# Graph network kernel: the second half of the middle written out, the first layer's result kept in SBUF

### What does this kernel compute?

```python
def reference(x, src, dst, edge_attr, ...):            # 6250 nodes, 100000 edges, 256 features, f32
    h = relu(layernorm(x))
    agg = zeros_like(x).at[src].add(edge_attr)          # layer 0: sums of edge rows
    w = softmax(sum(q * k) / sqrt(32)); attn = w * v    # q from h, k and v from u
    h = relu(concat([h, agg, attn @ Wo.T + bo]) @ W1.T + b1)
    x = x + (h @ W2.T + b2)                             # the first layer's result, x1
    h = relu(layernorm(x))                              # second half of the middle from here
    ht = relu(h @ lW1 + lb1)
    msg = sigmoid(exp(w_param) * ht[src] + b_param)     # a table g of sigmoids, gathered by src
    fsum = segment_sum(msg, dst)                        # layer 1: sums of gathered rows
    s = clip(fsum, 1e-6, 0.9999999)
    c = (log(s / (1 - s)) - b_param) / exp(w_param)
    bundle = concat([ht, c]) @ Wn + bn
    return x + (h + relu(bundle / norm(bundle)))
```

### What was edited?

The loops of the middle become straight code in Python order, chunk after chunk, with two-deep or five-deep buffer waits that go by the chunk's number. The result x1 is written over the chunk's own sums in `agg` rather than in a ring slot, and is neither stored to nor loaded from DRAM. GpSimd adds h to it there, the store of y0 reads it there, and GpSimd clears each chunk once that store has landed. What is left out of the diff are the same rewritings of loop into straight code.

```diff
--- before
+++ after
@@ SyncE
-            def x1_store(i, q, last):
-                hold(sp, s_x1, i * CHB + q + 3)
-                hold(sp, s_bn, i * CHB + q + 1)
-                sp.dma_start(x1_dram[...], slot2k(ring, q)).then_inc(s_xs[q], 16)
...
-            def x1_load(i, q, last, ahead=0):
-                hold(sp, s_ys[q], 16 * i + 16 * ahead + 16)
-                sp.dma_start(slot2k(ring, q), x1_dram[...]).then_inc(s_yl[q], 16)
...
+            def x_chunk(n):
+                q = n % CHB
+                if n >= CHB:
+                    sp.wait_ge(s_x1, n - CHB + 1)
+                sp.dma_start(pre[:, n * CH:(n + 1) * CH], pre_dram[n]).then_inc(s_yl[q], 16)
+                x_rows(n)
+            def y0_store(n):
+                sp.wait_ge(s_y0, n + 1)
+                sp.dma_start(y0_dram[n], agg[:, n * CH:(n + 1) * CH]).then_inc(s_ys[n % CHB], 16)
+            def ht_store(n):
+                sp.wait_ge(s_ht, n + 1)
+                sp.dma_start(ht_dram[n], pre[:, n * CH:(n + 1) * CH]).then_inc(s_hs, 16)
+            def g_store(n):
+                sp.wait_ge(s_gc, n + 1)
+                sp.dma_start(g_chunks[n], slot2k(ring, CHB + n % CHB)...).then_inc(s_gs[n % CHB], 16)
+            for n in range(NW + 3):
+                if n < NW:
+                    y0_store(n)
+                if 1 <= n <= NW:
+                    ht_store(n - 1)
+                if n >= 3:
+                    g_store(n - 3)
@@ GpSimd
-            gp.wait_ge(s_p1, NW)
-            gp.memset(agg[:, :], 0.0).then_inc(s_z2, 1)
-            with gp.Fori(0, CBODIES) as i:
-                for q in range(CHB):
-                    gp.wait_ge(s_h2, i * CHB + q + 1)
-                    gp.tensor_tensor(slot2k(ring, q), slot2k(ring, q), slot2k(ring, CHB + q), ALU.add).then_inc(s_y0, 1)
+            def clear(n):
+                gp.wait_ge(s_ys[n % CHB], 16 * (n // CHB) + 16)
+                gp.memset(agg[:, n * CH:(n + 1) * CH], 0.0).then_inc(s_z2, 1)
+            for n in range(NW):
+                gp.wait_ge(s_h2, n + 1)
+                at = agg[:, n * CH:(n + 1) * CH]
+                gp.tensor_tensor(at, at, slot2k(ring, n % CHB), ALU.add).then_inc(s_y0, 1)
+                if n >= 4:
+                    clear(n - 4)
+            for n in range(NW - 4, NW):
+                clear(n)
@@ ScalarE
-            def norm_relu2(i, q):
-                n = i * CHB + q
-                act.wait_ge(s_yl[q], 16 * CBODIES + 16 * i + 16)
-                hold(act, s_gs[q], 16 * i + 16)
...
+            def norm_relu2(n):
+                if n >= CHB:
+                    act.wait_ge(s_t2, n - CHB + 1)
+                    act.wait_ge(s_y0, n - CHB + 1)
+                for k in range(2 * n, 2 * n + 2):
+                    r = act.activation(slot2k(ring, n % CHB)[...], agg[:, k * D:(k + 1) * D], ACT.Relu, ...)
+                r.then_inc(s_h2, 1)
+            for n in range(3):
+                norm_relu2(n)
+            for n in range(NW):
+                if n + 3 < NW:
+                    norm_relu2(n + 3)
+                ...                                    # sigmoid of chunk n
@@ VectorE
-                dve.tensor_tensor(xq, pt[2 + q % 2][:, :], xq, ALU.add).then_inc(s_x1, 1)
+                dve.tensor_tensor(agg[:, n * CH:(n + 1) * CH], pt[2 + n % 2][:, :], xq, ALU.add).then_inc(s_x1, 1)
...
+            def g_out(n):
+                dve.wait_ge(s_t3, n + 1)
+                if n >= CHB:
+                    dve.wait_ge(s_gs[n % CHB], 16 * (n // CHB))
+                dve.tensor_copy(slot2k(ring, CHB + n % CHB), (pA, pB)[n % 2][:, :]).then_inc(s_gc, 1)
+            h2_out(0)
+            h2_out(1)
+            for n in range(NW):
+                ht_out(n)
+                if n + 2 < NW:
+                    h2_out(n + 2)
+                if n:
+                    g_out(n - 1)
+            g_out(NW - 1)
-            dve.wait_ge(s_z2, 1)
+            dve.wait_ge(s_z2, NW)
@@ TensorE
+            h2_transpose(0)
+            h2_transpose(1)
+            for n in range(NW):
+                ht_product(n)
+                if n + 2 < NW:
+                    h2_transpose(n + 2)
+                if n:
+                    g_transpose(n - 1)
+            g_transpose(NW - 1)
```

More of the change, by code:

```diff
@@ L133, in do @@
         self.sync()
-def hold(eng, sem, value):
-    eng.wait_ge(sem, value)
-    eng.nop(nofuse=True)
 def gnn_program(nc, a, out):
@@ L149, in sem @@
             return ctx.enter_context(nc.semaphore(name))
-        x1_dram = nc.dram_tensor("x1_scratch", (NW, P, CH), F32).ap()
         y0_dram = nc.dram_tensor("y0_scratch", (NW, P, CH), F32).ap()
@@ L330, in gnn_program @@
         s_xl = [sem(f"s_xl{q}") for q in range(CHB)]
-        s_xs = [sem(f"s_xs{q}") for q in range(CHB)]
         s_xb, s_p1, s_t1, s_r, s_p2, s_x1, s_bn = (sem(n) for n in
@@ L517, in _ @@
             sp.wait_ge(s_ps, 16 * NW)
[L518 to L527, removed]
@@ L550, in _ @@
-            streamed(x_chunk, x1_store)
-            def x1_load(i, q, last, ahead=0):
-                hold(sp, s_ys[q], 16 * i + 16 * ahead + 16)
-                sp.dma_start(slot2k(ring, q), x1_dram[bass.ds(i * CHB + (q + ahead * CHB), 1)].rearrange("o p f -> (o p) f")).then_inc(s_yl[q], 16)
-            def y0_g_store(i, q, last):
-                n = i * CHB + q
[L559 to L565, removed]
@@ L567, in _ @@
-            for q in range(CHB):
-                sp.wait_ge(s_xs[q], 16 + 16 * CBODIES)
-            streamed(x1_load, y0_g_store)
+            def x_chunk(n):
[5 more added lines that the diff above has]
+            for n in range(NW):
+                x_chunk(n)
+            def y0_store(n):
+                sp.wait_ge(s_y0, n + 1)
+                sp.dma_start(y0_dram[n], agg[:, n * CH:(n + 1) * CH]).then_inc(s_ys[n % CHB], 16)
@@ new lines, in ht_store @@
+            def ht_store(n):
[3 more added lines that the diff above has]
+                sp.wait_ge(s_gc, n + 1)
+                sp.dma_start(g_chunks[n], slot2k(ring, CHB + n % CHB).rearrange("p (j f) -> p j f", j=2)).then_inc(s_gs[n % CHB], 16)
+            for n in range(NW + 3):
[5 more added lines that the diff above has]
+                    g_store(n - 3)
@@ L659, in _ @@
                 gathers(a["edge_attr"], g)
-            gp.wait_ge(s_p1, NW)
-            gp.memset(agg[:, :], 0.0).then_inc(s_z2, 1)
-            with gp.Fori(0, CBODIES) as i:
-                for q in range(CHB):
-                    gp.wait_ge(s_h2, i * CHB + q + 1)
-                    gp.tensor_tensor(slot2k(ring, q), slot2k(ring, q), slot2k(ring, CHB + q), ALU.add).then_inc(s_y0, 1)
+            def clear(n):
[9 more added lines that the diff above has]
+                clear(n)
             for q in range(CHB):
-                gp.wait_ge(s_ys[q], 16 + 16 * CBODIES)
-                gp.wait_ge(s_gs[q], 16 + 16 * CBODIES)
+                gp.wait_ge(s_gs[q], 16 * CBODIES)
             gp.wait_ge(s_hs, 16 * NW)
@@ L824, in _ @@
                 n -= 2
-                act.wait_ge(s_t1, n + 3)
+                act.wait_ge(s_t1, n + 1)
                 act.activation(slot2k(ring, CHB + n % CHB), pre[:, n * CH:(n + 1) * CH], ACT.Relu).then_inc(s_r, 1)
@@ L830, in _ @@
             act.wait_ge(s_ln, 2)
-            def norm_relu2(i, q):
-                n = i * CHB + q
-                act.wait_ge(s_yl[q], 16 * CBODIES + 16 * i + 16)
-                hold(act, s_gs[q], 16 * i + 16)
[L837 to L840, removed]
-                r.then_inc(s_h2, 1)
@@ L843, in _ @@
[L843 to L857, removed]
@@ L859, in _ @@
-            act.wait_ge(s_t3, 2 + NW)
+            def norm_relu2(n):
[3 more added lines that the diff above has]
+                for k in range(2 * n, 2 * n + 2):
+                    r = act.activation(slot2k(ring, n % CHB)[:, k % 2 * D:(k % 2 + 1) * D], agg[:, k * D:(k + 1) * D],
+                                       ACT.Relu, bias=nmr[:, k:k + 1], scale=rstd[:, k:k + 1])
+                r.then_inc(s_h2, 1)
@@ new lines, in _ @@
+            act.activation(warm, wexp[0:1, 0:1], ACT.Sigmoid)
+            for n in range(3):
[3 more added lines that the diff above has]
+                    norm_relu2(n + 3)
+                act.wait_ge(s_ht, n + 1)
+                if n >= 2:
+                    act.wait_ge(s_t3, n - 1)
+                for m in range(KD):
+                    r = act.activation(slot2k(dist, n % 2)[:, m * WIN:(m + 1) * WIN], pre[:, n * CH + m * WIN:n * CH + (m + 1) * WIN],
+                                       ACT.Sigmoid, bias=vec("bp", m), scale=wexp[:, m:m + 1])
+                r.then_inc(s_sg, 1)
@@ L860, in _ @@
+            act.wait_ge(s_t3, NW)
             stage_onehots(JOBS1 // QUAD, -(-len(ORDER) // QUAD))
@@ L1250, in add_sums @@
                 pc_ = pre[:, n * CH:(n + 1) * CH]
-                dve.tensor_tensor(pc_, pt[n % CHB % 2][:, :], pc_, ALU.add).then_inc(s_t1, 1)
+                dve.tensor_tensor(pc_, pt[n % 2][:, :], pc_, ALU.add).then_inc(s_t1, 1)
```

(107 more changed lines are left out.)

### Where does the old version spend its time?

The page is one execution under the profiler, slowest core; times in us unless marked ns, Lnnn a source line. Parts: engine busy times, 40 slices in busy tenths (PEclk is TensorE's granted clock), DMA queues, the critical chain, the costliest instruction groups (busy, mean ns, idle before and its releaser), DMA issues.

```text
span 2749.1 us, 37581 instructions
## 1 busy us (share of the span) xinstructions
PE 1967.5 (72%) x9329; PEld 1367.5 (50%) x9329; DVE 2030.7 (74%) x6057; ACT 1332.7 (48%) x4292; POOL 1805.9 (66%) x1687
## 2 busy tenths in 40 slices
PE   1459994667777777778977566777777777776785
PEld 0347773454354354355765445535535535544474
DVE  2685545787987997997774588799799799753586
ACT  0124444445645645645235444564564564564554
POOL 1477777777777777773022477777777777777246
PEclk9669995799999999999998768899999899986898
DMA  9888878635633333332656533333333333333243
GB/s 383 243 173 185 186 142 218 151 98 134 152 101 102 104 98 102 102 98 70 219 185 221 167 102 100 104 101 98 102 103 97 102 103 97 103 105 105 81 138 109
DMA packets 181579, 370.26 MB, mean 135 GB/s; under 512 B 32281, under 2 KB 100659, under 8 KB 178818
## 3 DMA queue, kind: packets, MB, share of 16 engines
q0 software_dynamic: 93168, 219.39, 31.7%
q1 hardware_dynamic: 77010, 113.58, 12.9%
q10 hardware_dynamic: 11200, 35.00, 3.3%
HBM read 281.48 MB, written 99.46 MB: 139 GB/s over the span
## 4 chain that ended last, share of the span: by engine, by line
DVE 36%; PE 24%; issue 13%; POOL 9%; DMA 8%; SPq 3%; ACT 3%; DVEq 2%; ACTq 0%; POOLq 0%
PE bank L1392 22%; DVE agg L1155 16%; POOL store L649 7%; DMA store<-g_table,idx_all 4%; DVE oh L1087 3%; DVE hits L1083 3%; DVE cum L1012 3%; DVE cum L1042 2%; DVE store L1079 2%; DMA store<-in_edge_attr,idx_all 2%; DVEq L1147 2%; SPq L451 1%; DVE msk L905 1%; ACT store L717 1%; DVE store L905 1%
## 5 line engine op out<-in xcount | busy, mean ns | idle before, releaser
L1392 PE MATMUL bank<-store,oh 128*128 (+1 forms) x6770 | 1448.5, 360 | 537.5 <-DVE agg L1155 139.2
L1392 PEld LDWEIGHTS bank<-store,oh 128*128 128x128 f32 (+1 forms) x6770 | 941.8, 165 | 1020.0 <-issue 457.4
L1155 DVE TENSOR_TENSOR agg<-bank,agg 128x256 f32 x1845 | 769.0, 417 | 319.9 <-PE bank L1392 242.1
L649 POOL DMA_INDIRECT store<-g_table,idx_all x785 | 778.0, 991 | 255.4 <-issue 168.1
L789 ACT ACTIVATE oh<-dist 128x128 f32<-128x128 f32 x1845 | 534.5, 304 | 821.8 <-PE bank L1392 791.8
L649 POOL DMA_INDIRECT store<-in_edge_attr,idx_all x628 | 635.1, 1011 | 195.0 <-issue 132.8
L781 ACT ACTIVATE dist<-iota,nloc_all 128x128 f32<-128x128 f32 x1845 | 582.6, 386 | 68.9 <-DVE nloc_all L1127 68.1
L623 POOL DMA_INDIRECT agg_copy<-agg x160 | 255.4, 1596 | 165.8 <-ACT agg L744 73.3
L1087 DVE TENSOR_TENSOR oh<-hits,v 125x512 f16<-125x512 f16 x720 | 285.7, 420 | 7.3 <-DVE nmr L993 0.2
L1079 DVE TENSOR_TENSOR store<-iota,ttab 125x628 f16<-125x628 f16 x360 | 172.0, 478 | 71.1 <-PE bank L1392 70.5
L1392 PE MATMUL bank<-agg 128*128 128x256 f32 (+2 forms) x480 | 125.5, 416 | 101.3 <-issue 55.9
(11 more groups left out here) (196 smaller groups left out, 1467.7 us busy)
## 6 DMA issues: line engine op xcount, KB each, us to landing
agg_copy<-store ACTq DMA_DIRECT2D x4, 6400.0 KB, 35.8
agg<-in_edge_attr SPq DMA_DIRECT2D x39, 512.0 KB, 5.1
store<-in_x SPq DMA_DIRECT2D x72, 256.0 KB, 4.8
agg_copy<-agg_copy POOLq DMA_DIRECT2D x16, 800.0 KB, 7.1
store<-g_table,idx_all POOLq DMA_INDIRECT x785
store<-in_edge_attr,idx_all POOLq DMA_INDIRECT x628
pre_scratch<-store SPq DMA_DIRECT2D x25, 256.0 KB, 5.3
agg<-agg_copy SPq DMA_DIRECT2D x25, 256.0 KB, 7.9
```

Of the source, the lines that this page charges most:

```text
L649: gp.indirect_dma_start(out=store[:, at % RING * D:(at % RING + 1) * D], out_offset=None, in_=table_dram, in_offset=bass.IndirectOffsetOnA ...
L1155: dve.tensor_tensor(to, pt[n % TB][:, 0:D], to, ALU.add).wait_op(s_mm, n + 1, "sem-ge").then_inc(s_acc, 1)
L1392: return pe.matmul(o, l, r, start=start, stop=stop, skip_group_check=skip)
```

### What were the times without the change?

| what | before |
|---|---|
| time, median of three runs | 2751.17 us |
| profiled execution, span | 2749.1 us |
| TensorE matmul busy | 1967.5 us, 72% |
| VectorE busy | 2030.7 us, 74% |
| ScalarE busy | 1332.7 us, 48% |
| GpSimd busy | 1805.9 us, 66% |
| HBM read, written | 281.48 MB, 99.46 MB |

### Faster or slower?

Run time went down by 2.3%.

The changed kernel takes 2688.94 us (median of four runs, 2686.17 to 2693.51 us), against 2752.8 us before (2750.54 to 2756.52 us, four runs). The ratio is 0.9773, with a 95% interval from 0.9759 to 0.9788: 63.9 us less. The direction is the one predicted.

A forecast was written before the change was run, and what follows sets the result against it. The prediction took the second half to be bound by five draining bodies, each waiting for x1's load. Savings of 39 us there, 4 us between the halves and 5 us in the first half made 48 us: 2703 us, range 2690 to 2720 us.

The forecast's parts named there:

- The second half is bounded by its drains and by the load of x1; without them TensorE's pace holds: Second half: each body of five drains, then waits 3.83 or 3.80 us for x1; without that, products follow 2.60 us apart.
- 2.9 us a chunk and 4 us for the ends, 39 us less: Second half: 73 us of chunks plus 4 us for filling and last store, 77 us instead of 116.6 us.
- The estimate of 340 GB/s for full queues: Second half: from 63% busy at 214 GB/s, queues could move about 340 GB/s, 2.3 us a chunk for the stores.
- 4 us from the memset between the halves: Between the halves: GpSimd's whole-buffer memset seems to hold VectorE's 4.70 us operation; without it 4 us go.
- 5 us in the first half from a quarter less traffic: First half: the store of x1, a quarter of the traffic at 220 GB/s, goes; TensorE leaves little room; 5 us saved.
- The way to the slow side, three stores at 160 GB/s: Second half: back-to-back stores no faster than 160 GB/s give 4.9 us a chunk, 123 us, whole about 2753 us; slower 0.02.

### Why was the prediction right in its direction, and what it missed?

The cause of the gain: the second half of the middle fell from 120.45 us to 75.3 us, 45.2 of the 57.3 us between the traces, because with x1 kept in the sums' buffer `agg` the five ring slots that had held it were free for h, so that h and g no longer shared five slots, and because the chunks then ran on without a drain at the end of each body of five. With h put back into the slot of g, and all else as changed, the second half took 121.3 us: all of the gain in that stretch was gone. With the slots free and the bodies of five drained again, it took 101.9 us. With the chunks in straight order but x1 in DRAM and the slots shared, it took 119.1 us. So the straight order alone gained next to nothing in that stretch, the free slots with the drains kept 18.5 us, and only both together the 45.2 us.

Each part of the forecast, with what it measured:

- **The second half is bounded by its drains and by the load of x1; without them TensorE's pace holds.** I read this from the loads of x1 in the chain of waits, 3.83 and 3.80 us, once a body. The pace was right: a chunk takes 2.60 us now, as between two products inside a body before, and transposing g twice lengthened the stretch by 10.7 us, what the added work takes. The drain was right: it costs 26.6 us when put back. The step that failed is that removing the loads of x1 was what let the chunks follow one another. Straight order with the ring as it was gained nothing (119.1 us in that stretch), and x1 loaded from DRAM into a place of its own, with h and g apart, cost it only 2.1 us. The wait that a straight order meets is that of h for the store of g five chunks earlier, in a loop of 9.55 to 9.87 us for two chunks. Up to 1.8 us of it are TensorE at a lower clock (an estimate): where h and g shared five slots and all else was as changed, the granted clock fell to 0.62 while TensorE made its product after a pause of 2.3 us, and it was 1.00 in the changed kernel's steady stretch. In the trace of before the wait for the store of g didn't show: with bodies that drain, the wait that ended last at their start was x1's load. I had listed what the change takes away from the queues, and not which buffer it frees. The forecast of this term held because the change did both at once, and that was luck; for the straight order alone it would have been wrong by its whole size.
- **2.9 us a chunk and 4 us for the ends, 39 us less.** The term that was mis-sized most. The stretch I summed, 116.6 us, ended 3.9 us before the first gather; to the same point it now takes 71.4 us, not 77. I had added 0.3 us to the 2.60 us for stores that could come close to TensorE, and they never did: they moved 262 GB/s with the DMA engines 73% busy. That is 8 us too much for 25 chunks; the ends took 6.4 us (71.4 less 25 times 2.60), where I had 4. The estimate of 340 GB/s for full queues was good for these tiles. With x1 stored and loaded again they were full, at 351 GB/s, and TensorE kept its pace. At that rate the three stores of a chunk, 0.79 MB, need 2.2 us, less than the 2.60 us. The Trainium skill ("DMA: Bandwidth & Descriptors", Specifications) gives about 358 GB/s as the HBM limit of one core. The 351 GB/s lie under it, but the traces do not show it as a limit: in the first 67.3 us of the changed kernel, for the most part stores to DRAM, the same engines moved 380 GB/s.
- **4 us from the memset between the halves.** The stretch gave 5.3 us. VectorE's operation of 4.70 us takes 0.18 us. Cutting the memset of the kernel before into 25 pieces brought it to 0.52 us, with GpSimd as busy as ever, and the stretch from 9.5 to 6.4 us; so the memset held it, for as long as one instruction lasts, and that was 3.1 us of the 5.3 us. The Trainium skill ("SBUF — State Buffer", Who interferes with whom) says that a `tensor_scalar` of VectorE in its two-port mode and GpSimd take one pair of ports for a whole instruction, and the other waits: the trace agrees in that the operation ended with the memset, at 1425.3 us, while `tensor_tensor` operations beside it kept their 0.24 us. The rest of the 5.3 us is the table load of ScalarE, which straight code issues before the wait for the coefficients (9.5 to 8.7 us with the loops written out alone), and the round trip of x1 through DRAM, which stood in the chain there once the hold was gone.
- **5 us in the first half from a quarter less traffic.** It gave 9.3 us. With the stores of x1 put back alone, from the sums' buffer, the first half took 110.7 us instead of 103.6 us, and 109.8 us in the kernel that loaded x1 back as well; so 6 to 7 us are the stores', and the rest was not tested. I had sized it by TensorE's busy time, 102.9 us of 112.0, as if little room were left; but a busy TensorE in that column is not one at its peak, and the same 500 matmuls take 3.89 us a chunk, 97 us, where nothing holds them up.
- **The way to the slow side, three stores at 160 GB/s.** It did not come near: 262 GB/s over the stretch. (The 2753 us there hold 4 us for the ends on top of the 123 us for the second half.)

The three gains that were forecast all came out larger than forecast, by 6.2 us (45.2 for 39), 1.3 us (5.3 for 4) and 4.3 us (9.3 for 5). That is 11.8 us of the 14 us between the forecast and the median. The other 2.3 us lie within what four runs of one kernel differ by (2686.17 to 2693.51 us). The range was drawn too tight on that side by 1.1 us.

### What carries over to other kernels?

When a change keeps a tile where it was and frees its slots, ask first who gets them: a slot is held from its first write to the landing of the store that empties it, and five of them gave 4.9 us a chunk here where TensorE needed 2.60 us, while ten cost 1.7 us in the whole stretch. A drained loop hides such a wait, so that a straight order alone may gain nothing. Where a long GpSimd instruction stands beside small VectorE operations of the kind that it holds (a `tensor_scalar` here, not `tensor_tensor`) on the path, cut it into pieces or move it.

### What did the runs show of the hardware that was not expected?

- One memset of 10.77 us held a VectorE `tensor_scalar` of 50 columns for 4.5 us; in pieces of about 0.5 us the same operation took 0.52 us, against 0.18 us alone.
- With the DMA engines at a share of 1.00 and 351 GB/s, TensorE lost nothing: 358 matmuls in 58.0 us, where the changed kernel at a share of 0.83 had 359. The loads ran five chunks ahead.
- A pause of 2.3 us in each turn of a loop was followed by 5 us at a granted clock of 0.72 and 0.62; eight matmuls stood 2.85 us in the chain there, and 1.73 us in an unbroken stretch at 1.00.
- Between the landing of the last store of g and the first gather, the chains of eleven traces hold 3.15 or 3.16 us in which the profile shows nothing (3.19 us in the kernel before and in the one with its memset in pieces); where GpSimd ran a memset until after that landing, the first gather came 0.15 us behind the memset. What the pause is was not tested.
